# A one-hot comparison against a broadcast lane column in place of a per-partition scalar

## The chip, the cores and the metric

The kernel runs on one core of one Trainium2 chip. The metric is device microseconds of one execution, the median of the runs; lower is better.

## The reference

A graph attention layer and a gated mixture of eight three-layer experts, each with a layer norm before it and a residual around it. There are 6250 nodes of 256 features and 100000 edges, sorted by destination.

```python
def _L0_gnn_ref(Xe, src, dst, W_dis):
    q = Xe @ W_dis.T * 0.25
    E = jnp.sum(q[src] * q[dst], axis=-1)
    aij = jax.nn.relu(E)
    rij = jax.nn.relu(-E)
    A_sum = jax.ops.segment_sum(aij, dst, num_segments=n_nodes)
    R_sum = jax.ops.segment_sum(rij, dst, num_segments=n_nodes)
    XeA_sum = jax.ops.segment_sum(Xe[src] * aij[:, None], dst, num_segments=n_nodes)
    denom = A_sum + R_sum + 0.01
    return (XeA_sum + Xe * R_sum[:, None]) / denom[:, None]

def _L0_ffn_ref(x, Wr, br, W1, b1, ..., Wo, bo):
    feat = jnp.mean(x, axis=0)
    w = jax.nn.softmax(feat @ Wr + br, axis=-1)
    h = jnp.einsum('bfd,edh->bfeh', x, W1) + b1
    h = jax.nn.relu(_bn(h, g1, be1, m1, v1))
    h = jnp.einsum('bfeh,ehk->bfek', h, W2) + b2
    h = jax.nn.relu(_bn(h, g2, be2, m2, v2))
    y = jnp.einsum('bfeh,ehd->bfed', h, Wo) + bo
    return jnp.einsum('bfed,fe->bfd', y, w)
...
x = x + _L0_gnn_ref(_layernorm(x, axis=-1), src, dst, L0_gnn_W_dis)
x = x + _L0_ffn_ref(_layernorm(x, axis=-1)[None], ...)[0]
```

## The kernel before

The edges are cut into 110 batches of 1024 (4 steps of 2 x 128). For each batch POOL gathers the source rows by 8 indirect DMAs, and a DMA lays the batch's 1024 destination offsets, as bf16, across all partitions in `hot_t`; DVE turns them in place into a one-hot (`one_hot_t`), with which TensorE picks the destinations' q (`q_of_destinations`), and DVE and ScalarE form the weights and weighted rows (`weights`). A second one-hot (`hot`) and TensorE then sum the messages into `prod`, and DVE adds them to `acc`. After three batches of lead the program goes on in slots, one batch and one expert of one group of three node blocks in each: the matrix products of three experts in flight stand between the messages on TensorE, and on DVE the low halves of the activations (`low_1`, `low_2`), the gated sum (`finish`), and the next group's layer norm (`residual`, `norm`) stand between the steps of the batch. Each engine works its list in the fixed order of the program; `one_hot_t(k + 2)` stands in the middle of DVE's slot, before `residual` and `low_2`.

Of the kernel before, what the change touches and what calls it, by code (L numbers as in the profile page):

```python
# [26 lines left out]
P = 128  # L27


def graph_mixture(nc, x, src, dst, w_dis, wr, br, bn1, bn2, w1, w2, wo, bo, out):  # L30
# [22 lines left out]
    SUB = SB * H  # L53
# [33 lines left out]
    with top:  # L87
        def sem(name):
            return top.enter_context(nc.semaphore(name))

        def sb(ctx, name, shape, dt):
            return ctx.enter_context(nc.sbuf_tensor(name, shape, dt))
# [20 lines left out]
        lane = sb(top, "lane", [P, 1], F32)  # L113
        step = sb(top, "step", [P, RING, SW], I32)
        hot_t = sb(top, "hot_t", [P, 2, SUB * P], BF16)
# [563 lines left out]
        with ExitStack() as pc:  # L679
# [38 lines left out]
            hot_t_ready, qd_done, weights_ready = sem("hot_t_ready"), sem("qd_done"), sem("weights_ready")  # L718
# [14 lines left out]
            def batch_of(slot):  # L733

                return LEAD + slot if LEAD + slot < NBATCH else None
# [393 lines left out]
            def _(dve):  # L1129
                V = nc.vector  # L1130
# [8 lines left out]
                def one_hot_t(k):  # L1139
                    if k >= NBATCH:  # L1140
                        return
                    dve.wait_ge(bc_in[k % 2], 16 * (k // 2 + 1))
                    V.tensor_scalar(hot_t[:, k % 2, :], hot_t[:, k % 2, :], lane[:], None, ALU.is_equal).then_inc(hot_t_ready, 1)

                def weights(k):
                    if k >= NBATCH:
# [133 lines left out]
                def low_w_(u):  # L1280
                    after(dve, wl_out[u % RW], 16 * (u // RW))
                    for v in range(KC * u, KC * (u + 1)):
# [3 lines left out]
                        V.tensor_tensor(low[:, u % RW, cols], raw[v % RV], wh[:, layer * NE + expert, cols].bitcast(F32), ALU.subtract).then_inc(low_w, 1)  # L1286

                one_hot_t(0)
                dve.wait_ge(step_in[0], 16)
                one_hot(0, 0)  # L1290
                weights(0)
                for s in range(1, SB):
                    one_hot(0, s)
                one_hot_t(1)
                link(V.memset(gate_s[:].bitcast(F32), 0.0))
                for k in range(LEAD):
                    if k + 1 < RING:
                        dve.wait_ge(step_in[(k + 1) % RING], 16)
                    block_at = places(k)
                    for s in range(SB):  # L1300
                        add(k, s, block_at)
                        one_hot(k + 1, s)
                        for n, u in enumerate(PART[k]):
                            if n * SB // len(PART[k]) == s:
                                low_w_(u)
                    one_hot_t(k + 2)
                    if k == LEAD - 1:
                        for stage in range(4):
                            residual(0, stage)
                        norm(0)  # L1310
                    weights(k + 1)
# [3 lines left out]
                for slot in range(SLOTS + 1):  # L1315
                    k = batch_of(slot)
# [72 lines left out]
```

## Time and profile before

| | |
|---|---|
| median of 3 runs | 1484.35 us (1482.19 to 1484.42) |
| profiled execution, its own time | 1481.92 us |
| its span | 1479.9 us |
| PE busy | 1393.8 us (94%) |
| DVE busy | 1170.3 us (79%) |
| ACT busy | 1075.6 us (73%) |
| POOL busy | 908.0 us (61%) |
| stretch 320 to 1260 us: PE, DVE, ACT, POOL busy | 934.87, 811.57, 739.06, 709.89 of 940 us |
| stretch 120 to 165 us: PE, DVE busy | 21.81, 29.04 of 45 us |
| the line of the change, L1143, DVE | x110, 57.9 us in all |

Busy time is the time in which an engine executes; waiting and issuing do not count. The span is from the first to the last instruction of the profiled execution. L1143 is line 1143 of the program.

### The profile page before, as it was taken

How to read it: one execution, taken by the hardware profiler on the slowest of the kernel's cores; microseconds unless marked ns; L12 is line 12 of the kernel's file. 1: busy time of each engine (PE TensorE's matmuls, PEld its weight loads, DVE VectorE, ACT ScalarE, POOL GpSimd, SP SyncE). 2: the span in 40 equal slices, each digit the busy share in tenths (PEclk: the TensorE clock that was granted, in tenths of full speed). 3: DMA queues.
4: the chain of work that ended last, by engine and by line, in shares of the span. 5: the costliest groups of instructions: out<-in, count | busy, mean ns of one | idle time of the engine just before them, and what ended most of it. 6: DMA issues, size and time to landing. Idle time of an engine off the chain costs nothing.

```text
span 1479.9 us, 29590 instructions
## 1 busy us (share of the span) xinstructions
PE 1393.8 (94%) x9042; PEld 1305.7 (88%) x9042; DVE 1170.3 (79%) x3185; ACT 1075.6 (73%) x2197; POOL 908.0 (61%) x942
## 2 busy tenths in 40 slices
PE   8943789999999999999999999999999999999998
PEld 6932678999999999999999999999999999999997
DVE  5655677888989888888888888888888888666664
ACT  3432667778877878777777777778787877777776
POOL 3625777777777777777777777777777776000000
PEclk7576799999999999999999999999999999999999
DMA  8566777767676777767676776777777776344444
GB/s 289 183 202 188 248 219 217 227 194 247 208 242 210 240 223 219 220 216 238 213 240 210 236 216 219 222 229 225 230 220 226 219 226 218 104 134 126 136 124 132
DMA packets 177539, 308.36 MB, mean 208 GB/s; under 512 B 40874, under 2 KB 79718, under 8 KB 177382
## 3 DMA queue, kind: packets, MB, share of 16 engines
q1 hardware_dynamic: 128742, 176.99, 37.0%
q0 software_dynamic: 42240, 122.61, 28.3%
q10 hardware_dynamic: 6400, 6.82, 1.3%
q8 instruction: 79, 1.29, 0.4%
q14 instruction: 78, 0.64, 0.1%
HBM read 285.68 MB, written 20.64 MB: 207 GB/s over the span
## 4 chain that ended last, share of the span: by engine, by line
PE 78%; POOL 6%; issue 3%; DVE 3%; ACT 1%; DMA 1%; DVEq 0%; ACTq 0%; POOLq 0%
PE bank L877 23%; PE bank L882 11%; PE bank L883 11%; PE bank L884 11%; PE bank L926 6%; POOL rows L127 6%; PE bank L927 6%; PE bank L928 6%; PE bank L867 1%; PE bank L946 1%; PE bank L939 1%; ACT h_f L1041 1%; DMA rows<-xn_table,step 1%; PE bank L963 0%; PE bank L953 0%
## 5 line engine op out<-in xcount | busy, mean ns | idle before, releaser
L127 POOL DMA_INDIRECT rows<-xn_table,step x880 | 869.6, 988 | 305.6 <-issue 257.4
L1041 ACT ACTIVATE h_f<-bank,bn_c,bn_s 128x384 f32<-128x384 f32 (+1 forms) x544 | 355.8, 654 | 189.0 <-PE bank L884 186.1
L877 PE MATMUL bank<-rows,hot 128*128 128x258 f32 x1760 | 427.6, 387 | 9.7 <-issue 9.7
L1024 ACT ACTIVATE rows<-rows 128x256 f32<-128x256 f32 x880 | 376.2, 497 | 77.6 <-DVE rows L1156 77.1
L877 PEld LDWEIGHTS bank<-rows,hot 128*128 128x128 f32 x1760 | 335.0, 193 | 50.0 <-issue 11.1
L1259 DVE TENSOR_TENSOR h_lo<-h_f,h_hi 128x384 fp32r<-128x384 f32 (+1 forms) x272 | 146.4, 543 | 157.4 <-ACT h_hi L1056 156.1
L926 PE MATMUL bank<-wh,h_hi 128*128 128x256 f32 x784 | 244.6, 312 | 10.2 <-issue 10.2
L927 PE MATMUL bank<-wh,h_lo 128*128 128x256 f32 x784 | 220.8, 282 | 0.0
L928 PE MATMUL bank<-wl,h_hi 128*128 128x256 f32 x784 | 219.5, 280 | 0.0
L1177 DVE TENSOR_TENSOR acc<-acc,bank 128x258 f32 x440 | 183.3, 417 | 12.1 <-PE bank L877 11.3
L1162 DVE TENSOR_TENSOR hot<-iota,step 128x256 f32<-128x256 f32 x440 | 184.4, 419 | 0.0
L882 PE MATMUL bank<-h_hi,wh 128*128 128x384 f32 (+1 forms) x544 | 181.6, 334 | 0.3
L882 PE MATMUL bank<-xh,wh 128*128 128x384 f32 (+1 forms) x544 | 180.8, 332 | 0.0
L883 PE MATMUL bank<-xl,wh 128*128 128x384 f32 (+1 forms) x544 | 180.4, 332 | 0.0
L884 PE MATMUL bank<-xh,wl 128*128 128x384 f32 (+1 forms) x544 | 180.0, 331 | 0.0
L884 PE MATMUL bank<-h_hi,wl 128*128 128x384 f32 (+1 forms) x544 | 179.9, 331 | 0.0
L883 PE MATMUL bank<-h_lo,wh 128*128 128x384 f32 (+1 forms) x544 | 179.7, 330 | 0.0
L1254 DVE TENSOR_TENSOR h_lo<-h_f,h_hi 128x384 fp32r<-128x384 f32 (+1 forms) x272 | 139.2, 542 | 39.9 <-ACT h_hi L1050 27.4
L1276 DVE SCALAR_TENSOR_TENSOR acc<-bank,gate,acc 128x256 f32<-128x256 f32 x392 | 165.6, 477 | 4.6 <-PE bank L928 2.7
L926 PEld LDWEIGHTS bank<-wh,h_hi 128*128 128x128 f32 x784 | 148.1, 189 | 17.2 <-issue 14.9
L1050 ACT CAST h_hi<-h_f 128x384 fp32r<-128x384 f32 (+1 forms) x272 | 135.9, 500 | 26.0 <-ACT h_f L1041 2.6
L1056 ACT CAST h_hi<-h_f 128x384 fp32r<-128x384 f32 (+1 forms) x272 | 135.9, 500 | 24.8 <-ACT h_f L1041 1.5
(176 smaller groups left out, 1935.9 us busy)
## 6 DMA issues: line engine op xcount, KB each, us to landing
wl<-wl_rows SPq DMA_DIRECT2D x408, 256.0 KB
hot_t<-dst_rows SPq DMA_DIRECT2D x110, 256.0 KB
rows<-xn_table,step POOLq DMA_INDIRECT x880
xt_f<-xn_table SPq DMA_DIRECT2D x15, 384.0 KB
xg<-in_x SPq DMA_DIRECT2D x15, 384.0 KB
out<-acc SPq DMA_DIRECT2D x15, 384.0 KB
xn_table<-rows ACTq DMA_DIRECT2D x4, 1088.0 KB, 6.8
rows<-in_x SPq DMA_DIRECT2D x4, 1024.0 KB, 8.4
```

The lines of the kernel that those rows point to most:

```text
L127: pool.indirect_dma_start(out=rows[:, r, s, :], out_offset=None, in_=table_ap, in_offset=bass.IndirectOffsetOnAxis(ap=step[:, r, s:s + 1], ...
L877: mm = M(prod[s % 2][:, 0:MW], hot[:, s, h, :], rows[:, k % RING, s * H + h, 0:MW], start=(h == 0), stop=(h == H - 1))
L882: M(out_, a, hi, start=first, stop=False)
L883: M(out_, a, lo, start=False, stop=False)
L884: return M(out_, b, hi, start=False, stop=last)
L926: M(to(j), hi, wh[:, 2 * NE + e, rhs], start=(k == 0 and j % 2 == 0), stop=False, skip_group_check=True)
L927: M(to(j), lo, wh[:, 2 * NE + e, rhs], start=False, stop=False, skip_group_check=True)
L928: mm = M(to(j), hi, wl[:, 2, e % 2, rhs], start=False, stop=(k == KC - 1), skip_group_check=True)
L1024: A(rows[:, r, s, 0:D], rows[:, r, s, 0:D], ACT.Copy, scale=rows[:, r, s, D:D + 1]).then_inc(msg_ready, 1)
L1041: A(h_f[:, m, 0:T], zed[m][:, 0:T], ACT.Relu, bias=bn_c[:, layer, 2 * e + m:2 * e + m + 1], scale=bn_s[:, layer, 2 * e + m:2 * e + m + 1]) ...
L1162: V.tensor_tensor(hot[:, s], iota[:].unsqueeze(1).broadcast_to([P, H, P]), step_dst[:, k % RING, SUB + s * H:SUB + (s + 1) * H].unsqueeze( ...
L1177: V.tensor_tensor(a, a, prod[s % 2][:, 0:MW], ALU.add).then_inc(added, 1)
```

## The change

The comparison of 1024 bf16 columns reads the lane number as a second tensor, a column of 1 fp32 element per partition repeated 1024 times by its access pattern, and no longer as a scalar operand.

```diff
@@ one_hot_t, of @block.vector
                     dve.wait_ge(bc_in[k % 2], 16 * (k // 2 + 1))
-                    V.tensor_scalar(hot_t[:, k % 2, :], hot_t[:, k % 2, :], lane[:], None, ALU.is_equal).then_inc(hot_t_ready, 1)
+                    V.tensor_tensor(hot_t[:, k % 2, :], hot_t[:, k % 2, :], lane[:].broadcast_to([P, SUB * P]), ALU.is_equal).then_inc(hot_t_ready, 1)
```

## Rows read from the trace of the kernel before

**Rows 1.** Groups by form, DVE: line, shapes, count; busy us, mean ns; idle before.
```profile
L1259 DVE TENSOR_TENSOR h_lo<-h_f,h_hi 128x384 fp32r<-128x384 f32 x240 | 133.3, 558 | 144.5 <-ACT h_hi L1056 143.5
...
L1143 DVE TENSOR_SCALAR hot_t<-hot_t,lane 128x1024 bf16<-128x1024 bf16 x110 | 57.9, 526 | 4.4 <-PEq L130 4.4
...
L540 DVE TENSOR_TENSOR dclamp<-dclamp,dst_f 128x1024 f32<-128x1024 f32 x1 | 1.2, 1226 | 0.0
```

**Rows 2.** Timeline, 646.5 to 649 us: start us, us, instruction, idle before.
```profile
646.85 1.25 DVE L1276 SCALAR_TENSOR_TENSOR acc<-bank,gate,acc 128x256 f32<-128x256 f32 x3
...
648.18 0.19 PEld L926 LDWEIGHTS bank<-wh,h_hi 128*128 128x128 f32 x1 [0.69 <-issue]
648.21 0.36 PE L926 MATMUL bank<-wh,h_hi 128*128 128x256 f32 x1 [0.48 <-issue]
```

**Rows 3.** Waits, 300 to 1250 us: engine, line, releaser; us in total, times, longest.
```profile
DVE h_lo L1259 <- ACT h_hi L1056: 100.0, 136, 1.3
...
PEld bank L926 <- issue: 8.6, 13, 0.9
```

## The prediction

> In the steady stretch TensorE sets the pace: it is busy 934.87 of 940 us. DVE, with 811.57 us, is second.
>
> The change moves no data and no order; it makes one DVE instruction per batch longer. The scalar form takes 526 ns for 1024 bf16 columns. The nearest row for two tensor operands at that width is the f32 one of 1226 ns [rows 1]. I take one column per DVE cycle for the new form, since the repeated operand is f32: about 1.2 us, 0.7 us more each, 77 us of DVE time over 110 batches.
>
> Most of it is hidden. The comparison stands just before the second low half, and there DVE waits for ScalarE in nearly every slot: 136 waits of 100.0 us in all, over some 92 slots, so 1.1 us per slot, more than 0.7 [rows 3].
>
> It is not hidden in two places. Once per group of eight slots DVE also does the layer norm of the next group, and there TensorE already waits for the gated sum: the sum ends at 648.1 us and layer 3 starts at 648.21, after 0.48 us of idle [rows 2]; such waits come 13 times in about 12 groups [rows 3]. Two comparisons run shortly before it, 1.4 us more, of which DVE's own idle absorbs about 1.0. I count 0.4 us for each of 15 groups, 6 us. In the first batches (120 to 165 us), where TensorE is half idle and waits on the DVE chain, four comparisons bring about 2 us. Sum: 8 us.
>
> The strongest way to the other side: DVE's idle swallows the surplus in the layer norm slots too, and the start hides behind the gathers, which ends at 1484.5 us, no change. Above my figure, longer two-tensor reads could slow POOL's gathers, which are busy 709.89 us of the 940 and nearly gapless: 0.1 us per batch would be another 10 us.
>
> I predict 1491 us, with a range of 1485 to 1504. Chances: faster by over 0.2% 0.03, within 0.2% 0.2, slower by over 0.2% 0.77.

## The result and the profile after

The kernel was run four times in each form.

| | before | after |
|---|---|---|
| median | 1483.27 us | 1511.01 us |
| lowest to highest | 1480.18 to 1484.42 us | 1505.7 to 1512.09 us |
| profiled execution, its span | 1479.9 us | 1503.6 us |

The change makes the kernel slower: the ratio is 1.0192, 95% interval 1.0167 to 1.0216, or 27.7 us on the medians. The forecast was 1491 us, at most 1504 us.

From the page of the kernel after, the busy times and POOL's gathers:

```profile
PE 1405.5 (93%) x9042; PEld 1303.8 (87%) x9042; DVE 1241.0 (83%) x3185; ACT 1074.9 (71%) x2197; POOL 938.4 (62%) x942
...
L127 POOL DMA_INDIRECT rows<-xn_table,step x880 | 900.1, 1023 | 303.6 <-issue 261.6
```

The groups by form of the kernel after, DVE, answering to [rows 1]:

```profile
L1143 DVE TENSOR_TENSOR hot_t<-hot_t,lane 128x1024 bf16<-128x1024 bf16 x110 | 134.1, 1219 | 4.3 <-PEq L130 4.3
L1259 DVE TENSOR_TENSOR h_lo<-h_f,h_hi 128x384 fp32r<-128x384 f32 x240 | 131.6, 557 | 101.1 <-ACT h_hi L1056 99.4 <-issue 0.6
```

One comparison now takes 1219 ns and no longer 526: 0.69 us more, as forecast, and 76.2 us in all. DVE's busy time grew by 70.7 us. The idle time before the second low halves (L1259) fell from 144.5 to 101.1 us, so only 43.4 us of the surplus was taken there.

The same stretch of time, 320 to 1260 us, after the change (columns: stretch, length, busy us and instructions of PE, PEld, DVE, ACT, POOL; granted clock, DMA share, GB/s):

```profile
320.00:1260.00 940.00, 926.11 (x6056) 865.84 (x6056) 848.90 (x2150) 722.52 (x1479) 724.20 (x708) 1.00 0.70 218
```

It holds 6056 matmuls; the same view of the kernel before has 6182 (934.87 us busy). At the new pace the work of the old stretch takes 940 x 6182 / 6056 = 959.6 us, 19.6 us more. The clock is 1.00 in both, so the loss is not one of clock. It is for the most part a loss of pace in the steady stretch, and it has a place in the program. The first step of the next group's residual runs once per group of eight slots; here are its first and last start 12 groups apart, in the timeline of the kernel before, and then of the kernel after:

```profile
210.94 0.87 DVE L1192 SCALAR_TENSOR_TENSOR acc<-acc,xg 128x256 f32<-128x256 f32 x2
...
1217.89 0.86 DVE L1192 SCALAR_TENSOR_TENSOR acc<-acc,xg 128x256 f32<-128x256 f32 x2
```

```profile
211.29 1.32 DVE L1192 SCALAR_TENSOR_TENSOR acc<-acc,xg 128x256 f32<-128x256 f32 x3
...
1240.11 1.32 DVE L1192 SCALAR_TENSOR_TENSOR acc<-acc,xg 128x256 f32<-128x256 f32 x3
```

A group took 83.91 us (1006.95 / 12) and takes 85.74 us (1028.82 / 12): 1.83 us more, 22 us over 12 groups, of 23.7 us between the two spans. The first 211 us differ by only 0.35 us, but the two executions did not begin alike: the first comparison, up to whose start nothing is changed, starts at 120.81 us in the trace of the kernel before and at 118.35 in that of the kernel after (from 116.54 to 124.55 us over all the traces of this case). Counted from the first gather of the second batch, as below, the changed kernel loses 4.9 us by the third group (177.92 beside 173.00 us), 19.8 over the next 11 groups (943.21 beside 923.45) and 1.6 behind them.

The waits from 300 to 1250 us after the change (columns as in [rows 3]), which shows L1259's 100.0 us as 57.7 now:

```profile
DVE h_lo L1259 <- ACT h_hi L1056: 57.7, 103, 1.0
...
PEld bank L867 <- issue: 14.2, 24, 0.7
...
PEld bank L926 <- issue: 11.3, 15, 0.9
ACT sd L1060 <- DVE var L1207: 11.1, 11, 1.0
...
PEld bank L939 <- DVE xg L1214: 5.7, 11, 0.7
```

L867 is the product that reads the one-hot of the change, L939 the transposition of the normed rows, L926 layer 3. In the same stretch of the kernel before, TensorE's weight loads wait for L867 not at all and for L939 once (0.5 us). Now L867 waits about twice per group, in the slots with e = 5 and e = 6 of every group and in no other slot (e numbers the eight slots of a group from 0), and L939 once. With the longer wait at L926 (11.3 us beside 8.6) that is 22.1 us of new waits in 950 us; the pace loses 20.3 us in the same time. The two need not agree exactly, as weight loads overlap with products. "issue" hides the releaser, but the timeline shows it. The timeline of the kernel after, in the slots with e = 5 and 6 of one group:

```profile
650.22 1.22 DVE L1143 TENSOR_TENSOR hot_t<-hot_t,lane 128x1024 bf16<-128x1024 bf16 x1
...
651.95 0.46 PEld L867 LDWEIGHTS bank<-q_parts,hot_t 128*128 128x128 bf16 x8 [0.58 <-issue]
...
652.81 0.17 DVE L1207 TENSOR_SCALAR var<-mv 128x3 f32<-128x3 f32 x1
...
653.01 0.20 ACT L1060 ACTIVATE sd<-var 128x3 f32<-128x3 f32 x1 [1.03 <-DVE var L1207]
653.12 0.66 ACT L1041 ACTIVATE h_f<-bank,bn_c,bn_s 128x384 f32<-128x384 f32 x1
653.86 0.52 ACT L1056 CAST h_hi<-h_f 128x384 fp32r<-128x384 f32 x1
...
654.41 0.56 DVE L1259 TENSOR_TENSOR h_lo<-h_f,h_hi 128x384 fp32r<-128x384 f32 x1 [0.97 <-ACT h_hi L1056]
...
658.73 0.19 PEld L926 LDWEIGHTS bank<-wh,h_hi 128*128 128x128 f32 x1 [0.88 <-issue]
...
662.44 1.22 DVE L1143 TENSOR_TENSOR hot_t<-hot_t,lane 128x1024 bf16<-128x1024 bf16 x1
...
664.17 0.46 PEld L867 LDWEIGHTS bank<-q_parts,hot_t 128*128 128x128 bf16 x8 [0.67 <-issue]
```

The reader sees two things. First, the one-hot lands at 651.44 and 663.66 us, and the weight load, which has waited for 0.58 and 0.67 us, takes it up 0.51 us later. Second, DVE's 0.97 us of idle before the second low half is a round trip that DVE itself starts: its variance ends at 652.98, ScalarE, which has waited 1.03 us for it, takes the square root, and only behind it in its list the activation and rounding that DVE then waits for. The same place in the kernel before, 10 us earlier:

```profile
642.38 0.20 ACT L1060 ACTIVATE sd<-var 128x3 f32<-128x3 f32 x1 [0.34 <-DVE var L1207]
...
643.78 0.56 DVE L1259 TENSOR_TENSOR h_lo<-h_f,h_hi 128x384 fp32r<-128x384 f32 x1 [1.10 <-ACT h_hi L1056]
```

DVE's idle time was 1.10 us there and is 0.97 us now, though two comparisons of the group have been prolonged ahead of it. ScalarE's wait for the variance grew in its stead, by 0.69 us. Of the surplus this idle time took up 0.13 us.

The comparison with e = 4 brings no wait of TensorE, but DVE has no pause behind it. The slot from this comparison to the next, before (629.75 to 640.20 us) and after (639.06 to 650.22 us):

```profile
629.75:640.20 10.45, 10.45 (x70) 9.92 (x69) 10.19 (x28) 8.06 (x17) 7.99 (x9) 1.00 0.71 237
```

```profile
639.06:650.22 11.16, 11.16 (x74) 10.59 (x73) 10.83 (x29) 8.35 (x18) 8.59 (x9) 1.00 0.75 250
```

DVE, the third busy time, is idle for no more than 0.26 and 0.33 us of it, and the slot is 0.71 us longer.

### The profile page after: what moved, and what is told of

It is laid out like the page before. It is cut to its first block, busy times and chain, and to the rows that moved or that the text cites. A ratio compares the mean times of both kernels' runs of the same rounds, so it can differ in the third digit from the quotient of the medians.

```text
span 1503.6 us, 29590 instructions
## 1 busy us (share of the span) xinstructions
PE 1405.5 (93%) x9042; PEld 1303.8 (87%) x9042; DVE 1241.0 (83%) x3185; ACT 1074.9 (71%) x2197; POOL 938.4 (62%) x942
## 4 chain that ended last, share of the span: by engine, by line
PE 68%; DVE 8%; POOL 8%; issue 6%; ACT 2%; DMA 1%; DVEq 0%; ACTq 0%; POOLq 0%
PE bank L877 19%; PE bank L882 10%; PE bank L883 10%; PE bank L884 10%; POOL rows L127 8%; PE bank L926 6%; PE bank L927 5%; PE bank L928 5%; PE bank L867 2%; DVE acc L1177 1%; PE bank L946 1%; ACT h_f L1041 1%; PE bank L939 1%; DVE hot_t L1143 1%; DVE acc L1196 1%
## 5 line engine op out<-in xcount | busy, mean ns | idle before, releaser
L127 POOL DMA_INDIRECT rows<-xn_table,step x880 | 900.1, 1023 | 303.6 <-issue 261.6
L926 PE MATMUL bank<-wh,h_hi 128*128 128x256 f32 x784 | 243.6, 311 | 12.9 <-issue 12.9
L1259 DVE TENSOR_TENSOR h_lo<-h_f,h_hi 128x384 fp32r<-128x384 f32 (+1 forms) x272 | 144.7, 541 | 112.7 <-ACT h_hi L1056 110.9
L1177 DVE TENSOR_TENSOR acc<-acc,bank 128x258 f32 x440 | 183.1, 416 | 10.9 <-PE bank L877 10.3
L926 PEld LDWEIGHTS bank<-wh,h_hi 128*128 128x128 f32 x784 | 147.8, 189 | 20.8 <-issue 18.4
```

Source lines behind the costliest of these rows:

```text
L127: pool.indirect_dma_start(out=rows[:, r, s, :], out_offset=None, in_=table_ap, in_offset=bass.IndirectOffsetOnAxis(ap=step[:, r, s:s + 1], ...
L926: M(to(j), hi, wh[:, 2 * NE + e, rhs], start=(k == 0 and j % 2 == 0), stop=False, skip_group_check=True)
L1177: V.tensor_tensor(a, a, prod[s % 2][:, 0:MW], ALU.add).then_inc(added, 1)
```

## The experiments

Theory A: DVE's time counts, and counts almost in full in the comparisons of the slots e = 4, 5 and 6. The next group's residual and layer norm stand behind the comparisons with e = 4 and 5; the one with e = 6 carries none of them and is the first comparison behind them. Its rivals: the same cost at every comparison (B), and slower gathers and transfers through the reading of a second tensor (C).

Each time is the median of a run's executions, beside that of the kernel before in the same series. The traces are also compared part by part: from the first gather of the second batch to the start of the third group's residual (the early part), and from there over 11 groups.

| kernel | early part, us | 11 groups, us |
|---|---|---|
| before | 173.00 | 923.45 |
| after | 177.92 | 943.21 |
| long form in slots e = 4, 5, 6 | 173.88 | 943.45 |
| long form in all other comparisons | 176.04 | 927.10 |
| scalar form, reduction ahead of it | 172.69 | 943.04 |
| long form in the first five alone | 174.88 | 924.05 |
| before, square root moved | 173.53 | 915.83 |
| after, square root moved | 179.13 | 933.33 |

**Two-tensor form in the slots with e = 4, 5, 6 alone (39 of 110).** Kernel e_heavy:

```diff
+                    if k >= 2 + LEAD and (k - 2 - LEAD) % NE in (4, 5, 6):
                         V.tensor_tensor(hot_t[:, k % 2, :], hot_t[:, k % 2, :], lane[:].broadcast_to([P, SUB * P]), ALU.is_equal).then_inc(hot_t_ready, 1)
+                    else:
+                        V.tensor_scalar(hot_t[:, k % 2, :], hot_t[:, k % 2, :], lane[:], None, ALU.is_equal).then_inc(hot_t_ready, 1)
```

> The two-tensor form only in the slots with e = 4, 5 and 6 (39 of the 110 comparisons: those where DVE has the next group's residual and layer norm between the steps of its batch), the scalar form in all others. Theory A: the surplus is paid only where DVE's chain is the longest through a group, which is these three slots; there the time per group of eight slots rose from about 84.0 to 85.8 us, so the three alone bring nearly all of it: 1503 to 1508 us against 1483 before. Rival B: the surplus costs about the same at every comparison (through slower gathers of POOL, or through TensorE's wait for each one-hot): 39 of 110 of 27.7 us, 10 us, so about 1493 us.

Measured: 1507.41 us beside 1481.68, ratio 1.0179 (1.0157 to 1.0201), 25.7 us. Groups by form of DVE, and then the stretch 320 to 1260 us:

```profile
L1144 DVE TENSOR_TENSOR hot_t<-hot_t,lane 128x1024 bf16<-128x1024 bf16 x39 | 47.4, 1216 | 0.0
L1146 DVE TENSOR_SCALAR hot_t<-hot_t,lane 128x1024 bf16<-128x1024 bf16 x71 | 36.3, 512 | 4.3 <-PEq L130 4.3
```

```profile
320.00:1260.00 940.00, 926.00 (x6054) 865.58 (x6053) 814.33 (x2148) 722.90 (x1481) 706.81 (x710) 1.00 0.70 220
```

The pace is that of the full change (6054 matmuls beside 6056; 11 groups in 943.45 us beside 943.21), though DVE is busy only 814.33 us, hardly more than the 811.57 before. Theory A holds, B falls: about a third of the comparisons costs the whole loss of pace. DVE's average share does not show this.

**The complement (71 of 110).** Kernel e_light, the condition negated:

```diff
+                    if not (k >= 2 + LEAD and (k - 2 - LEAD) % NE in (4, 5, 6)):
```

> The complement: the two-tensor form in the first five comparisons and in the slots with e = 0, 1, 2, 3 and 7 (71 of 110), the scalar form in slots with e = 4, 5 and 6. Theory A: DVE's idle before the second low halves takes the surplus, so 1483 to 1488 us. Rival B, the same cost at every comparison: 71 of 110 of 27.7 us, 18 us, so about 1501 us.

Measured: 1492.54 us beside 1481.68, ratio 1.0079 (1.005 to 1.0108), 10.9 us. Both expectations missed: it costs far less than its share in number, but not nothing. Its gathers on the page, the stretch 320 to 1260 us, and its waits from 300 to 1250 us:

```profile
L127 POOL DMA_INDIRECT rows<-xn_table,step x880 | 891.5, 1013 | 307.5 <-issue 265.7
```

```profile
320.00:1260.00 940.00, 933.48 (x6161) 879.50 (x6160) 843.77 (x2186) 736.81 (x1507) 722.44 (x715) 1.00 0.71 222
```

```profile
POOL rows L127 <- issue: 218.5, 717, 0.3
...
DVE qq L1154 <- DMA rows<-xn_table,step: 5.6, 8, 1.7
```

DVE waits here for gathers, 5.6 us in eight waits; in the kernels before and after no such wait is among the waits of the stretch. A gather takes 1013 ns and 0.30 us pass to the next, 10.5 us for a batch of eight, and 940 us hold 715 gathers, 10.5 us for eight: POOL works almost without a pause, at the pace of the whole. So theory C has a share, where the gathers are prolonged and the slots short. The matmul count puts this run's loss in the stretch at 940 x 6182 / 6161 - 940 = 3.2 us, the 11 groups at 3.7 us. Of the 10.8 us between the spans of the two profiled executions, 3.7 lie ahead of the first comparison, where nothing is changed (it starts at 124.55 us beside 120.81), 3.0 in the early part and 4.0 behind it. So about 7 us of that execution belong to the edit; how the other executions divide, no trace shows.

**The scalar form with a reduction ahead of it whose result nobody reads.** Kernel e_reduce, on the kernel before:

```diff
+                    V.tensor_reduce(spare[:], iota[:, 0:118].unsqueeze(1).broadcast_to([P, 6, 118]), AX.X, ALU.max)
                     V.tensor_scalar(hot_t[:, k % 2, :], hot_t[:, k % 2, :], lane[:], None, ALU.is_equal).then_inc(hot_t_ready, 1)
```

> The scalar form everywhere, with one more DVE instruction ahead of each of the 110 comparisons: a reduction over 708 f32 columns with one input in SBUF and an output of 6 columns that nobody reads. It should hold DVE for about as long as the two-tensor form does above the scalar one, 0.74 us from start to start. Theory A, only DVE's time counts: the same 1508 to 1514 us as with the change, and POOL's gathers less prolonged than with it (their mean rose from 988 to 1023 ns with the change). Rival C, that the reading of two tensors in SBUF slows POOL and the transfers and costs the time that way: less than half of the loss, under 1497 us.

Measured: 1501.95 us beside 1481.68, ratio 1.014 (1.012 to 1.016), 20.3 us; both expectations missed, the one of theory A by 6 us. Groups by form, the page's row of the gathers, and the stretch:

```profile
L1144 DVE TENSOR_REDUCE spare<-iota 128x6 f32<-128x708 f32 x110 | 96.8, 880 | 4.3 <-PEq L130 4.3
...
L1145 DVE TENSOR_SCALAR hot_t<-hot_t,lane 128x1024 bf16<-128x1024 bf16 x110 | 53.2, 483 | 0.0
```

```profile
L127 POOL DMA_INDIRECT rows<-xn_table,step x880 | 870.6, 989 | 326.2 <-issue 252.3
```

```profile
320.00:1260.00 940.00, 926.02 (x6047) 865.93 (x6045) 856.46 (x2237) 723.38 (x1480) 700.94 (x710) 1.00 0.70 220
```

The gathers are as short as before (989 ns beside 988), and still 20.3 us are lost, beside 27.7 with the change, and the pace of the steady stretch is that of the change (6047 matmuls beside 6056; 11 groups in 943.04 us beside 943.21). DVE's time alone makes the loss of pace. The reduction holds DVE 0.80 us from start to start (the trace has 646.05 and 646.85) where the two-tensor form adds 0.74, so theory A asked for no less than with the change, and in the 11 groups it had it.

What is missing lies for the most part in the early part: 172.69 us here, as in the kernel before, and 177.92 with the change. There the gathers run nearly without a pause, and a gather that starts during a long comparison takes up to twice its time. The second comparison of the kernel after, and the gathers around it:

```profile
123.15 1.21 DVE L1143 TENSOR_TENSOR hot_t<-hot_t,lane 128x1024 bf16<-128x1024 bf16 x1
```

```profile
121.96 0.95 POOL L127 DMA_INDIRECT rows<-xn_table,step  x1 [0.30 <-issue]
123.21 1.98 POOL L127 DMA_INDIRECT rows<-xn_table,step  x1 [0.30 <-issue]
125.49 0.95 POOL L127 DMA_INDIRECT rows<-xn_table,step  x1 [0.30 <-issue]
```

In that trace the 109 gathers that start during a comparison take 1369 ns on average and the other 771 take 974; 25 take over 1.5 us, all of them among the 109. In the traces of the kernel before and of the reduction not one takes that long. The 32 gathers of the second to fifth batch took 41.0 to 41.6 us, from the first one's start to the start of the next batch, in the four traces with the scalar form there, and 43.8 to 44.4 in the four with the long form. So theory C costs time in the early part, and in the steady stretch only where DVE leaves room.

**ScalarE's square root behind the activation, on the kernel after** (e_after_sd) **and on the kernel before** (e_before_sd); the edit is the same in both:

```diff
-                    if g is not None and e == 5:
-                        deviation(g)
                     if two:
                         relu(1, *two, 1, mm_2, relu_2)
                         high_2(*two, 1)
+                    if g is not None and e == 5:
+                        deviation(g)
```

> The changed kernel, with one more edit: in ScalarE's slot e = 5 the square root of the layer norm (which waits for DVE's variance) stands behind the second activation and rounding of layer 2 and no longer ahead of them. Theory A says that DVE's 0.97 us of idle before the second low half of that slot is no slack but a round trip of DVE's own: variance, square root on ScalarE, activation behind it, low half. With the trip cut, that idle goes to near 0 and absorbs its part of the surplus: 8 to 12 us less than the changed kernel, 1498 to 1503 us. Rival D, that the idle has another cause (TensorE's product comes late): the idle stays, and the time stays at 1508 to 1514 us.

> The kernel before with the same edit on ScalarE (square root behind the second activation of layer 2 in slot e = 5), scalar comparison everywhere. It gives the base for the run beside it. Theory A: DVE's round trip is already on TensorE's path here (TensorE waits 0.69 us before layer 3 once per group), so up to 0.7 us per group of 12 full groups is gained, 1474 to 1481 us, and the two-tensor form then costs 17 to 27 us on top of it. Rival D: no change, 1481 to 1485 us.

Measured, beside 1480.89 us for the kernel before: on the kernel after 1502.47 us, ratio to before 1.0128 (1.0071 to 1.0184); on the kernel before 1474.52 us, ratio 0.9955 (0.993 to 0.9979). From the timeline of the latter, the same place as above, and the stretch 320 to 1260 us of it, then of the former:

```profile
638.08 0.28 DVE L1207 TENSOR_SCALAR var<-mv 128x3 f32<-128x3 f32 x1
638.16 1.02 DVE L1259 TENSOR_TENSOR h_lo<-h_f,h_hi 128x384 fp32r<-128x384 f32 x2
```

```profile
320.00:1260.00 940.00, 939.82 (x6235) 889.94 (x6234) 815.29 (x2213) 746.12 (x1525) 708.14 (x718) 1.00 0.72 225
```

```profile
320.00:1260.00 940.00, 934.03 (x6110) 875.99 (x6108) 858.51 (x2172) 730.49 (x1496) 723.65 (x711) 1.00 0.71 221
```

Both low halves now follow the variance without a gap: the idle time had no other cause than the trip, and rival D of the expectations, another cause, falls. The trip cost about 6 us in the kernel before. In the kernel after it is 8.5 us on the medians, which come from different series with intervals that touch; the 11 groups of the traces are 9.9 us shorter (7.6 in the kernel before). But the surplus stays: between these two kernels it is 28.0 us on the medians (from 1474.52 to 1502.47; 17 to 27 were expected), and 17.5 us over the 11 groups, beside 19.8 with the trip. Had the idle time absorbed about 1 us per group, the surplus would have grown without it by some 11 us over 11 groups; it did not grow.

**Only the five comparisons ahead of the slots.** Kernel e_lead, with the condition `k < 2 + LEAD` for the two-tensor form:

> The two-tensor form only in the first five comparisons, before the slots begin; the scalar form in the 105 of the slots. Theory A: these comparisons stand on the chain of the lead-in, where TensorE and DVE take turns, and the profiles show 2 to 3 us more from the first weights to the thirteenth with the changed form throughout: 1482.5 to 1485 us against 1481 before. Rival E: the light slots cost only what their trace shows in the steady stretch (5 us), and the rest of the 10.9 us that the form cost outside the slots with e = 4, 5 and 6 comes from the lead-in: 1486 us or more.

Measured: 1483.25 us beside 1481.61, ratio 1.0012 (0.9996 to 1.0028). 1.6 us, within the noise of the comparison. The traces show it more finely: from the start of the first comparison to that of the fifth pass 35.2 to 35.7 us in the three kernels with the scalar form alone there and 36.9 to 37.6 us in the four with the long form, 1.7 us more on average.

## Why the prediction was wrong

**The main cause.** Each comparison holds DVE 0.69 us longer, and in three of every eight slots, the two in which DVE also works on the next group's residual and layer norm and the one behind them, DVE has hardly any slack that could take it: with the long form in these 39 of 110 comparisons alone, the kernel took 1507.4 us, 25.7 us more than before, nearly all of the 27.7 us of the whole change. A group of eight slots takes 85.74 us and took 83.91. In the traces 11 groups took 943.2 us with the change, 943.5 with the long form in those three slots alone, 943.0 with the short form and an unrelated reduction of 0.80 us ahead of it, and 923.5 before. What is lost besides lies mostly in the first 180 us of the batches: 4.9 us, where the kernel with the reduction loses nothing, and where POOL's gathers run nearly without a pause and are prolonged by the second tensor.

**That TensorE sets the pace and DVE has room on average: right, and misleading.** TensorE was busy 934.87 of 940 us and DVE 811.57. With the long form in those three slots alone DVE was busy 814.33 us and TensorE's matmuls in the 940 us fell from 6182 to 6054. The room lay in other slots.

**The price of the new form, 0.7 us: right.** It was read off the row of a two-tensor f32 operation of that width (1226 ns): 526 ns became 1219. By the Trainium skill (VectorE: DVE Perf Modes, the perf-mode tier table), a scalar form on bf16 in SBUF can run at four elements per cycle, and a two-tensor form at two with bf16 and at one with f32. The trace agrees with the last rate for a bf16 tensor beside an f32 one.

**That DVE's wait for ScalarE hides it in the ordinary slots: nearly right.** With the long form everywhere but in the three slots the kernel took 1492.5 us, 10.9 us more for 71 comparisons; but 11 groups lost only 3.7 us. DVE's waits for ScalarE at that point fell from 100.0 to 60.3 us.

**That the layer norm slots lose 0.4 us per group, because DVE's own idle takes 1.0 of 1.4 us: this step failed.** The place was right, the size was not. It counted two comparisons where three lie on the chain: TensorE waited 0.67 us for the third one's one-hot, in the slot behind the layer norm. And it took as slack an idle time of 1.10 us that DVE causes itself: its variance goes to ScalarE for the square root, ScalarE does the activation behind it, and DVE waits for that. When DVE came later, the whole trip did, and the idle time was still 0.97 us: it took 0.13 us and not 1.0. With the square root moved behind the activation that idle vanished and the kernel took 1502.5 us with the long form and 1474.5 us with the short one. The loss per group is 1.83 us, four and a half times the 0.4 forecast; three comparisons at 0.74 us from start to start make 2.2 us, so about a sixth was absorbed. (The prediction multiplied by 15 groups; the 39 such comparisons lie in 13.)

**That the start loses 2 us, on DVE's chain: about right in size, for the most part not in the way.** From the first comparison to the fifth the four traces with the long form there take 1.7 us more on average than the three with the short form and nothing else; in the whole time this drowns in the noise (with the long form in the first five comparisons alone the ratio was 1.0012, 0.9996 to 1.0028). With an added reduction in place of the second tensor, which holds DVE as long, it is 36.0 us beside 35.5 before and 37.0 with the change, so DVE's time gives about a third of it.

**That POOL's gathers could suffer, as the way to more: a real effect and not the main one.** They took 1023 ns on average and 988 before. With a reduction of 0.80 us ahead of each comparison, and no second tensor, they stayed at 989 ns, and the kernel still took 20.3 us more, at the same pace of the steady stretch as the changed kernel. The difference to 27.7 us lies early: up to the third group the changed kernel lost 4.9 us and the one with the reduction none, and there the 32 gathers of the second to fifth batch took 43.9 us and not 41.0. What remains, about 2 us, is within the scatter of single executions, which for the changed kernel spread over 6.4 us.

## What to carry to other kernels

A longer instruction on an engine with room on average should be priced slot by slot: find the slots where that engine has no idle time, and count every copy of the instruction from there to the next real pause. Before an idle time is booked as slack, follow its releaser back: if the chain comes from the same engine (a statistic sent out, a result awaited), it moves along with the engine and absorbs next to nothing. When two executions are compared by their traces, count from a point up to which nothing is changed: here their starts alone differed by up to 8 us. For a comparison of bf16 data with a per-partition number, the scalar operand cost 526 ns on average and the broadcast f32 column 1219.

## What the runs showed of the hardware

- The comparison of 1024 bf16 columns takes 484 ns (median) with a per-partition scalar and 1218 ns with an f32 column broadcast as second tensor. The Trainium skill (VectorE: DVE Perf Modes, the section on the TRN2 errata) has (N+151)/0.96 ns for a two-tensor f32 add. For N = 1024 that is an estimate of 1224 ns, and this trace agrees to half a per cent though one tensor is bf16.
- POOL's indirect gathers slow down when DVE reads a second tensor from SBUF for long: 988 ns before, 1023 with 110 long comparisons, 1013 with 71, 997 with 39, and 989 with a reduction of like length that reads one tensor. The delay falls on the gathers that start during a long comparison: 1369 ns on average and up to 2.01 us, beside 974 for the others of the same trace. This agrees with the Trainium skill (GPSIMD Engine Reference, Key points), which has GpSimd and VectorE share their SBUF interfaces where a DVE instruction has two SBUF inputs or a 2-port mode. It matters here because eight gathers and their gaps take 10.3 to 10.6 us, and a slot 10.5 (83.91 / 8).
